# A pair's output product one step later, directly in front of the next pair's scores

## The diff under test

On TensorE the output product of a pair moves from five steps after the pair's even head to six, so it falls into the step in which another pair's scores are issued and stands directly in front of them. The transposition of the odd head, which stood in front of the scores of that step, now follows them. The even heads get a second buffer (`probT[2]`, alternating with `probT[0]`), and VectorE's wait before it writes one goes back by a pair. On ScalarE the copies of the side jobs now precede the copy of the output product, and the copy of the odd head's transposition follows the exponential.

```diff
@@ -115,7 +115,11 @@
         yg = carve(TB * TOPK * DIM).rearrange("p (t c d) -> p t c d", c=TOPK, d=DIM)
         z0, z1, z2 = (carve(TB * DIM).rearrange("p (t d) -> p t d", d=DIM) for _ in range(3))
         assert at[0] <= 11008
-        probT = [sb(f"probT{i}", [P, 3 * P]) for i in range(2)]
+        probT = [sb(f"probT{i}", [P, 3 * P]) for i in range(3)]
+
+        def turned(p, half):
+
+            return probT[1] if half else probT[2 * (p % 2)]
 
 
         arena_r = sb("arena_r", [P, 3072], F32R)
@@ -644,6 +648,8 @@
                 whose = PARTS[part]
                 nb = b + 1
                 for s in steps:
+                    for job in behind(part, b, s, 1):
+                        side_out(*job)
                     h = head_at(part, s, 5)
                     if h is not None and h % 2:
                         p = h // 2
@@ -651,14 +657,6 @@
                         if part != "first" or p >= 2:
                             act.wait_ge(g.oread, PAIRS * b + p - 1)
                         sc.activation(oT[p % 2][:], opair, ACT.Copy).then_inc(g.oev, 1)
-                    for job in behind(part, b, s, 1):
-                        side_out(*job)
-                    h = head_at(part, s, 3)
-                    if h is not None and h % 2 == 1:
-                        act.wait_ge(g.ptps, HEADS * b + h + 1)
-                        if part != "first" or h >= 2:
-                            act.wait_ge(g.pvd, PAIRS * b + h // 2)
-                        sc.activation(probT[1][:], bank[3][:, 0:3 * P], ACT.Copy).then_inc(g.ptev_a, 1)
                     if s == 6 and "prev" in whose:
                         act.wait_ge(g.oread, PAIRS * b)
                         act.wait_ge(g.fin, b)
@@ -673,6 +671,12 @@
                             sc.activation(prob[:, h % 4, c], sim[h % 2][:, c], ACT.Exp, scale=-1.0,
                                           bias=nmx[:, h % HEADS, t:t + 1],
                                           accum_out=den[:, h % HEADS, t:t + 1]).then_inc(g.exp, 1)
+                    h = head_at(part, s, 3)
+                    if h is not None and h % 2 == 1:
+                        act.wait_ge(g.ptps, HEADS * b + h + 1)
+                        if part != "first" or h >= 2:
+                            act.wait_ge(g.pvd, PAIRS * b + h // 2)
+                        sc.activation(probT[1][:], bank[3][:, 0:3 * P], ACT.Copy).then_inc(g.ptev_a, 1)
 
             entry("ahead", -1, range(AHEAD))
 
@@ -910,9 +914,9 @@
                         side_out(*job)
                     if h is not None and h % 2 == 0:
                         dve.wait_ge(g.ptps, HEADS * b + h + 1)
-                        if part != "first" or h >= 2:
-                            dve.wait_ge(g.pvd, PAIRS * b + h // 2)
-                        ve.tensor_copy(probT[0][:], bank[2][:, 0:3 * P]).then_inc(g.ptev_d, 1)
+                        if part != "first" or h >= 4:
+                            dve.wait_ge(g.pvd, PAIRS * b + h // 2 - 1)
+                        ve.tensor_copy(turned(h // 2, 0)[:], bank[2][:, 0:3 * P]).then_inc(g.ptev_d, 1)
                     if s % 2 == 0:
                         row_maxima(part, b, s)
 
@@ -1077,7 +1081,7 @@
                 whose = PARTS[part]
                 for s in steps:
                     todo = jobs(part, b, s)
-                    h = head_at(part, s, 4)
+                    h = head_at(part, s, 5)
                     if h is not None and h % 2:
                         p = h // 2
                         if part != "first" or p >= 1:
@@ -1085,18 +1089,10 @@
                         for half, evacuated in ((0, g.ptev_d), (1, g.ptev_a)):
                             pe.wait_ge(evacuated, PAIRS * b + p + 1)
                             r, hh = slice(half * DH, (half + 1) * DH), 2 * (p % PAIRS) + half
-                            te.matmul(opair[r, 0:SEQ], v[:, 0, hh * DH:(hh + 1) * DH], probT[half][:, 0:SEQ], start=True, stop=False)
-                            ins = te.matmul(opair[r, P:SEQ], v[:, 1, hh * DH:(hh + 1) * DH], probT[half][:, SEQ:3 * P],
+                            te.matmul(opair[r, 0:SEQ], v[:, 0, hh * DH:(hh + 1) * DH], turned(p, half)[:, 0:SEQ], start=True, stop=False)
+                            ins = te.matmul(opair[r, P:SEQ], v[:, 1, hh * DH:(hh + 1) * DH], turned(p, half)[:, SEQ:3 * P],
                                             start=False, stop=True)
                         ins.then_inc(g.pvd, 1)
-                    h = head_at(part, s, 3)
-                    if h is not None:
-                        pe.wait_ge(g.pn, TB * (HEADS * b + h + 1))
-                        if part != "first" or h >= 2:
-                            pe.wait_ge(g.ptev_a if h % 2 else g.ptev_d, PAIRS * b + h // 2)
-                        for k, c in enumerate((NNULL, K0 + NNULL, K0 + NNULL + P)):
-                            ins = te.transpose(bank[2 + h % 2][:, k * P:(k + 1) * P], prob[:, h % 4, c:c + P], ident[:])
-                        ins.then_inc(g.ptps, 1)
                     h = head_at(part, s, 0)
                     if h is not None and h % 2 == 0:
                         if part != "first" or h >= 2:
@@ -1107,6 +1103,14 @@
                                 ins = te.matmul(bank[half][:, c0:c1], qT[r, h // 2, q0:q0 + P], kT[r, h // 2, 0:c1 - c0],
                                                 start=True, stop=True)
                         ins.then_inc(g.sps, 2)
+                    h = head_at(part, s, 3)
+                    if h is not None:
+                        pe.wait_ge(g.pn, TB * (HEADS * b + h + 1))
+                        if part != "first" or h >= 2:
+                            pe.wait_ge(g.ptev_a if h % 2 else g.ptev_d, PAIRS * b + h // 2)
+                        for k, c in enumerate((NNULL, K0 + NNULL, K0 + NNULL + P)):
+                            ins = te.transpose(bank[2 + h % 2][:, k * P:(k + 1) * P], prob[:, h % 4, c:c + P], ident[:])
+                        ins.then_inc(g.ptps, 1)
                     for job in todo:
                         side_job(job, b)
                     if s == 5 and "prev" in whose:
```

## What the kernel has to compute

```python
# xn is the layer norm of x; attention normalises it once more and projects it to q, k, v
k = jnp.concatenate([nk, k], axis=2)          # two learned "null" keys in front of 256
v = jnp.concatenate([nv, v], axis=2)
q = _l2norm(q) * q_scale
k = _l2norm(k) * k_scale
sim = jnp.einsum('bhid,bhjd->bhij', q, k) * SCALE
sim = sim + slopes * bias                      # distance penalty, one slope per head
sim = jnp.where(causal[None, None], -neg, sim)
attn = jax.nn.softmax(sim, axis=-1)
out = jnp.einsum('bhij,bhjd->bhid', attn, v)
out = out.transpose(0, 2, 1, 3).reshape(b, n, h * dh)
return out @ Wout
...
# experts: a shared one, and the best two of eight for each token
x = x + attention(xn) + experts(xn)
```

## Baseline

| what | value |
|---|---|
| time, median of 3 runs | 505.96 us (504.67 to 506.59) |
| profiled execution: time, span | 505.71 us, 503.9 us |
| TensorE (PE) busy over the span | 433.5 us, 86% |
| VectorE (DVE) busy | 374.4 us, 74% |
| ScalarE (ACT) busy | 358.8 us, 71% |
| GpSimd (POOL) busy | 322.9 us, 64% |
| TensorE busy in 340 to 380 us | 37.61 of 40 us |
| granted TensorE clock in 340 to 380 us | 1.00 of full speed |

### One profiled run, no edit

How to read it: one execution, slowest core, us unless ns; L and a number is a source line. 1 busy time by engine, 2 the same in 40 slices (tenths; PEclk the granted TensorE clock), 3 DMA queues, 4 the chain that set the end, 5 groups by cost and what they waited for, 6 DMA issues and landing times.

```text
span 503.9 us, 11748 instructions
## 1 busy us (share of the span) xinstructions
PE 433.5 (86%) x2809; PEld 311.2 (62%) x2809; DVE 374.4 (74%) x1417; ACT 358.8 (71%) x1096; POOL 322.9 (64%) x496
## 2 busy tenths in 40 slices
PE   4856474999997998989998998999899899989985
PEld 3745343776775666756666665666566566657663
DVE  5695252655562996888889788879988987987884
ACT  3252262666666987878897897898689689879864
POOL 3747679900002789588867968887796887777140
PEclk9986565999999999999999999999999999999999
DMA  8961012222221000000001000000100000010010
GB/s 233 320 211 49 29 47 58 69 73 71 75 65 31 1 13 11 3 22 22 1 0 34 7 0 21 21 0 0 36 5 0 21 21 0 0 42 1 1 44 10
DMA packets 29711, 21.04 MB, mean 42 GB/s; under 512 B 3528, under 2 KB 27376, under 8 KB 29552
## 3 DMA queue, kind: packets, MB, share of 16 engines
q1 hardware_dynamic: 26816, 16.46, 11.0%
q0 software_dynamic: 2048, 4.20, 2.8%
q10 hardware_dynamic: 816, 0.03, 0.1%
HBM read 12.41 MB, written 8.26 MB: 41 GB/s over the span
## 4 chain that ended last, share of the span: by engine, by line
PE 31%; POOL 20%; issue 16%; DVE 15%; ACT 9%; DMA 4%; ACTq 1%; POOLq 1%; another core or an unknown queue 1%; DVEq 1%; SPq 0%
POOL rnorm L425 5%; PE bank L960 4%; POOL arena_b L505 4%; PE bank L1175 4%; POOL slot_x L415 3%; PE bank L962 3%; PE bank L961 3%; DVE arena_b L890 3%; DVE arena_b L867 3%; ACT arena_b L673 3%; DMA arena_b<-slot_x 2%; PE bank L1098 2%; POOL rpow L428 2%; PE bank L1107 2%; DVE arena_b L905 2%
## 5 line engine op out<-in xcount | busy, mean ns | idle before, releaser
L673 ACT ACTIVATE arena_b<-arena_b,nmx 128x130 f32<-128x130 f32 (+1 forms) x256 | 114.9, 457 | 29.5 <-DVE nmx L890 16.8
L890 DVE CUSTOM_DVE_ANT_0 arena_b<-bank,bias 128x130 f32<-128x130 f32 (+1 forms) x256 | 81.1, 354 | 27.7 <-ACT arena_b L673 13.6
L905 DVE TENSOR_SCALAR arena_b<-arena_b,rden 128x130 f32<-128x130 f32 (+1 forms) x256 | 87.0, 383 | 4.5
L428 POOL TENSOR_TENSOR rpow<-ssm,mhalf 128x8 f32<-128x8 f32 x32 | 53.1, 1658 | 35.1 <-DVE ssm L878 34.5
L1098 PE MATMUL bank<-ident,arena_b 128*128 128x128 f32 x384 | 67.0, 283 | 9.3 <-DVE arena_b L905 9.2
L441 POOL TENSOR_TENSOR arena_b<-arena_b,rnorm 128x512 f32<-128x512 f32 x64 | 66.9, 1045 | 8.4 <-POOL rnorm L431 3.8
L1098 PEld LDWEIGHTS bank<-ident,arena_b 128*128 128x128 f32 x384 | 43.8, 141 | 28.9 <-DVE arena_b L905 20.3
L1107 PE MATMUL bank<-arena_a 64*128 64x130 f32 (+1 forms) x512 | 59.5, 351 | 0.8 <-ACT arena_a L634 0.8
L425 POOL TENSOR_TENSOR rnorm<-ssm,mhalf 128x8 f32<-128x8 f32 x32 | 52.9, 1655 | 0.0
L611 ACT ACTIVATE arena_b<-bank 128x512 f32<-128x512 f32 x64 | 38.1, 595 | 19.2 <-PE bank L962 18.5
L673 ACT ACTIVATION_READ_ACCUMULATOR arena_b<-arena_b,nmx 128x1 f32 x256 | 50.9, 199 | 0.0
(11 more groups left out here) (205 smaller groups left out, 1043.6 us busy)
## 6 DMA issues: line engine op xcount, KB each, us to landing
slot_x<-probT SPq DMA_DIRECT2D x3, 832.0 KB, 8.8
arena_b<-slot_x SPq DMA_DIRECT2D x39, 64.0 KB, 2.0
slot_y<-arena_b SPq DMA_DIRECT2D x39, 64.0 KB, 1.5
arena_a<-in_L_attn_x_dram SPq DMA_DIRECT2D x2, 512.0 KB, 5.4
arena_b<-in_L_ffn_wd_dram SPq DMA_DIRECT2D x1, 1024.0 KB, 9.8
arena_b<-in_L_attn_Wkv_dram SPq DMA_DIRECT2D x1, 1024.0 KB, 8.4
arena_b<-in_L_attn_x_dram SPq DMA_DIRECT2D x8, 128.0 KB, 2.1
out_dram<-arena_b SPq DMA_DIRECT2D x8, 128.0 KB, 1.8
```

The source lines that it names most:

```text
L428: gp.tensor_tensor(rpow[:, j, :], ssm[:, j, :], mhalf[:, 0:HEADS // 2], ALU.pow).then_inc(g.pw, 1)
L673: sc.activation(prob[:, h % 4, c], sim[h % 2][:, c], ACT.Exp, scale=-1.0, bias=nmx[:, h % HEADS, t:t + 1], accum_out=den[:, h % HEADS, t:t ...
L890: ve.tensor_tensor_reduce(out=sim[h % 2][:, c], in0=bank[h % 2][:, c], in1=bias[:, c], scale=-SLOPES[h], scalar=3e38, op0=ALU.add, op1=ALU ...
L905: ve.tensor_scalar(pr, pr, rden[:, h % HEADS, t:t + 1], None, ALU.mult).then_inc(g.pn, 1)
```

## Timing with the edit

Slower: a run takes 5.4% more time than it did.

The changed kernel takes 532.5 us (528.28 to 535.89, 10 runs), the kernel before 504.65 us (503.25 to 506.59, 10 runs): a ratio of 1.0539, 95% interval 1.0504 to 1.0574. It is 27.9 us slower.

A forecast was written before the change was run, and what follows sets the result against it. TensorE was taken to set most of the pace, though only 31% of the chain; 5 to 11 us saved over 64 pairs if always the limit, 4 to 5 us expected, giving 501.5 us, range 494 to 508 us.

The forecast's parts named there:

- The passages: TensorE's switches between full-array and half-array products: one exit and one entry go per pair, saving 0.08 to 0.18 us.
- The direct passage from the product to the scores: On TensorE, one new switch per pair between the two half-array shapes; no profile row showed its price.
- almost without a gap: TensorE mid attention loop: instructions follow closely; longest kind of gap left is the transposition's wait, 8.9 us over 273 us.
- The odd head's wait: TensorE's transposition waiting for normalised probabilities, 8.9 us over 273 us; now to be partly filled by other work.
- The strongest way to the other side: Scores behind 0.81 us of product reach VectorE and ScalarE 0.4 us later per pair; loses up to 13 us, about 510 us.
- slack before the projection: The output's later evacuation was said to have several microseconds to spare before the output projection.

The follow-up runs named there:

- more cover still: Changed kernel with the output projection before the odd step's side jobs, and the odd head's transposition and its ScalarE copy moved into the odd step: 519.87 us, ratio 1.0225.

## Afterwards

### Why the prediction was wrong

The forecast was 501.5 us, from saved passages between full-array products and products on half of the array; the kernel took 532.5 us against 504.65 us.

**The main cause.** Each pair of heads has an even step, in which its scores are issued, and an odd one. Side jobs write two PSUM banks, the side banks. Where a side job of an odd step writes the bank that the step before has filled, TensorE must wait until ScalarE has copied it out. The output product, 0.81 us for a pair, used to stand in the odd step, inside this wait, and there it cost little. At one such place the bank was filled again 2.21 us after the fill before, both before and after the change; before, the product stood in between and TensorE did not wait; after, it waited 0.93 us. In the even step, in front of the scores, the product covers nothing.

TensorE's waits for side banks rose from 1.1 to 4.9 us in a sequence, its whole idle time from 2.75 to 7.7 us, and a sequence from 43.6 to 47.3 us. With the kernel before, the second buffer, and the product merely put behind the odd step's side jobs (and ScalarE's copy of it behind theirs), the kernel took 534.26 us against 507.63 us, with 4.5 us of waits for ScalarE's copies in a sequence, as in the changed kernel. And when the output projection (0.43 us) was put into the hole of the changed kernel, the time fell from 532.5 to 520.99 us, and the wait at that one place from 0.93 to 0.50 us.

**The passages: right.** The estimate was 0.08 to 0.18 us saved for a pair (over 64 pairs 5 to 11.5 us; the forecast says 11). The trace shows 0.16 us: the odd head's transposition takes 0.31 instead of 0.42 us, the even head's 0.25 instead of 0.30 us, and TensorE's busy time in a sequence fell from 40.85 to 39.59 us. The direct passage from the product to the scores, which was left without a price, added nothing: 0.81 us for the product, as before. The Trainium skill, TensorEngine Tiling (Array Packing), under Key Properties, says that a change of the tiling mode drains the engine; the trace agrees, with some 0.11 us at the entry into the scores and 0.05 us behind the output product.

**The step that failed** is that the place of the product matters only for the passages, with TensorE "almost without a gap" and its waits for side banks put at nothing. A nearly gap-free TensorE looked like an engine with little to wait for. It was so because the order of its program put the product where a bank was being emptied. The prediction looked at what the moved work would now stand next to, and not at what wait it had been standing in. Of TensorE's waits between 222 and 495 us it took the largest, 8.9 us for the normalisation, and passed over the next, which was the warning: a side job's transposition (L1053) that waits for ScalarE's copy.

```profile
PE bank L1053 <- ACT arena_a L620: 5.0, 9, 0.9
```

**The odd head's wait: right for this wait, wrong for the sum.** The odd head's wait for VectorE's normalisation was to be partly filled by the product and the scores. It went, from 1.14 us in a sequence to nothing. But the even head's rose from 0.31 to 0.98 us, the scores now wait 1.78 us for VectorE's row maxima, and TensorE's waits for VectorE's softmax work rose from 1.5 to 2.8 us together.

**The strongest way to the other side: right in direction, wrong in mechanism.** It was that the scores come 0.4 us later, with 510 us. In the changed kernel VectorE does wait longer for them (21.4 us between 222 and 495 us, against 3.9 us before). But with the second buffer and the product merely behind the side jobs it waited 4.6 us, and that kernel was as slow; and with the scores put in front of the product again the time rose to 560.76 us. So their lateness is not the main cost. The evacuation of the product was said to have slack before the projection; that holds for the projection, in front of which TensorE never waited, but ScalarE's program as a whole lost slack: it waits for the product 17.8 us between 222 and 495 us, where none of this was among its longest waits before.

**What stays open.** How much of the 27.9 us ScalarE's tie to the same step adds by itself was not separated: putting its copy last only moved the stall (40.2 us on the next copy, 541.97 us in all), and with the projection as cover its wait for the product shrank too, to 5.4 us. Side-bank waits rose by 3.8 us in a sequence; if each of the five that grew is counted with at most the product's 0.81 us, cover can account for about 2.9 us of it (an estimate). The rest lies mostly in the longest wait, which rose from 0.5 to 2.1 us, did not react to the projection as cover (2.1 us still) and is partly older: ScalarE starts on that bank 1.7 us after the recorded end of the product that fills it, and 1.1 us after it before the change. No run took it apart. With more cover still the kernel took 519.87 us, against 507.63 us for the kernel before, timed beside it; the gain in the odd steps was taken by a bank that VectorE frees late, so the 12.2 us that are left belong to several waits.

### What to carry to other kernels

Before a piece of work is moved in an engine's program, ask which wait it stands in now: look for the same bank or buffer filled just before it and just after it, and compare the time between these fillings with the time that the other engine needs to empty it. A busy share of 94% (37.61 of 40 us here) does not say that an engine would not wait; it can say that something has filled its waits. Here work that kept two fillings of the same bank apart was worth more where it stood than 0.16 us of switching for a pair.

### What the runs showed of the hardware

TensorE's clock fell at times in the changed kernel's attention loop, where it was granted in full before. In one sequence, from 260.3 to 307.6 us, TensorE stood still from about 272.4 to 274.2 us, and the windows view gives the granted clock (the column before the last two) as:

```profile
273.00:274.00 1.00, 0.00 (x0) 0.00 (x0) 0.99 (x5) 1.00 (x5) 0.92 (x2) 1.00 0.44 131
274.00:275.00 1.00, 0.83 (x8) 0.57 (x8) 0.87 (x4) 1.00 (x5) 0.84 (x2) 0.80 0.00 0
275.00:276.00 1.00, 1.00 (x7) 0.60 (x4) 0.83 (x3) 0.14 (x2) 0.92 (x5) 0.50 0.00 0
```

From 275 to 278 us the engine ran at the lower of its two levels, 1.2 instead of 2.4 GHz, and a transposition of three blocks there took 0.90 instead of 0.55 us. This is not what made the kernel slow: the sequence in front of it has the same pause (1.78 us), keeps the full clock, and takes the same 47.3 us. It is not free everywhere, though: a later sequence (354.9 to 403.1 us) with a mean granted clock of 0.93 took 48.2 us, and with the product behind the side jobs and the second buffer a sequence at 0.96 took 48.6 us and the next one, at the full clock, 47.2 us.
